# A decoder layer in fp32: the first group's opening by single tiles, and its context turned there

### What is the reference?

```
q, k, v = split(layernorm(x) @ w_qkv)                  # 16 heads of 128
x = x + softmax(q @ k.T / sqrt(128)) @ v @ w_o
kv = ctx[i] * ctx[j]                                   # 16 channels of 8 x 8, along the tokens
y = irfft(rfft(kv, 2 * L) * rfft(ssm_kernel, 2 * L))[:L] + kv * D
x = x + sum_i(y[i, j] * layernorm(x)[i])
x = x + layernorm(x) @ binarize(weight).T + bias
```

### What does the change do?

x of the first group is loaded as one tile, one tile and two tiles. The first head's q and k weights are loaded from ScalarE's queue instead of SyncE's. The first group's context is loaded right behind x, ahead of the other weights, instead of at head 5. The first two tiles have statistics, normalisation and transposes tile by tile, with the small copy in `ln_moments` left out. The warm-up of TensorE is 9 products of 128 columns in fp32 that start on the first constants, instead of 12 and 3 products of 512 columns. The context's two chunks are turned in the opening: chunk 0 into `bank_c` ahead of the first projection, chunk 1 into `bank_o0` within it, behind the second half's transposes, which move there too. ScalarE reads both after the second pair's v and output weights are split; the first group's places at heads 7 and 8 are empty.

```diff
-    USES = {"first": {**OWN, (6, 2): ("lin_w", 0)}, "middle": {**OWN, **FORMER}, "last": {**OWN_LAST, **FORMER}}
+    USES = {"first": {at: use for at, use in {**OWN, (6, 2): ("lin_w", 0)}.items() if use[0] != "ctx"}, "middle": {**OWN, **FORMER}, "last": {**OWN_LAST, **FORMER}}
...
+        first_ctx_bank = [bank_c, bank_o[0]]
...
-                    if h == 5 and kind == "first":
-                        sp.dma_start(ctx_sb[:, :, :], ctx_dram[0]).then_inc(ctx_loaded, 16)
...
-            load_x(0)
-            load_raw(0)
+            for b in range(2):
+                sp.dma_start(x_in[:, b], x_dram[0, :, b]).then_inc((first_tile_loaded, x_loaded[0])[b], 16)
+            sp.dma_start(x_in[:, 2:4], x_dram[0, :, 2:4]).then_inc(x_loaded[1], 16)
+            sp.dma_start(ctx_sb[:, :, :], ctx_dram[0]).then_inc(ctx_loaded, 16)
             load_prep(0)
...
+            def read_first_ctx():
+
+                act.wait_ge(first_ctx_turned, KC)
+                for c, src in enumerate(first_ctx_bank):
+                    last = nc.scalar.activation(ctx_T[:, c].rearrange("p h b i -> p b h i"),
+                                                src[:, :].rearrange("p (b h i) -> p b h i", b=NB, h=CH), ACT.Copy)
+                last.then_inc(first_ctx_read, 1)
...
                     if kind == "first" and t == 0:
                         prep_high(1)
+                        read_first_ctx()
...
+            for m in range(2):
+                act.dma_start(w_raw[:, 0, m], w_dram[m, :, :, 0:HD]).then_inc(w_loaded[0], 16)
             act.wait_ge(w_loaded[0], 32)
...
-            ln1_moments(0, 0)
-            ln1_moments(0, 1)
-            ln_normalise(0, 0, x_in, 0)
-            ln_normalise(0, 0, x_in, 1)
...
+            dve.wait_ge(first_tile_loaded, 16)
+            first_stats(0)
+            dve.wait_ge(x_loaded[0], 16)
+            first_stats(1).then_inc(ln_stats[0], 1)
+            first_moments(0)
+            dve.wait_ge(x_loaded[1], 16)
+            first_stats(2)
+            first_stats(3).then_inc(ln_stats[0], 1)
+            dve.wait_ge(ln_rstd[0], 1)
+            for b in range(2):
+                nc.vector.tensor_scalar(ln[:, b], x_in[:, b], mv[:, 0, b, 0:1], rstd[:, 0, b:b + 1], ALU.subtract,
+                                        ALU.mult).then_inc((first_tile_ready, ln_ready[0])[b], 1)
+            first_moments(1)
             dve.wait_ge(w_hi_ready, 1)
...
+            ln_normalise(0, 0, x_in, 1)
             xT_low(0)
             prep_low(0)
...
                         nc.tensor.matmul(bank_qk[m][:, t], w_lo[:, 0, m, c], xT_hi[:, c, t], start=False, stop=False)
+                transpose_second_half()
+                turn_first_ctx(1)
                 pe.wait_ge(xT_ready, 1)
...
+                if g == 0 and h == 0:
+                    pe.wait_ge(first_ctx_read, 1)
...
-                    nc.tensor.matmul(o[:, :], one_r[:, :].to_broadcast([P, P]),
-                                     one_r[:, :].to_broadcast([P, 512]), start=True, stop=True)
...
+                    nc.tensor.matmul(bank_s[:, 0:P], one[:, :].to_broadcast([P, P]), one[:, :].to_broadcast([P, P]),
+                                     start=True, stop=True)
...
+            def transpose_first_half():
+
+                for b in range(2):
+                    pe.wait_ge((first_tile_ready, ln_ready[0])[b], 1)
+                    for c in range(KC):
+                        last = nc.tensor.transpose(bank_v[:, (2 * c + b) * P:(2 * c + b + 1) * P],
+                                                   ln[:, b, c * P:(c + 1) * P], ident[:, :])
+                last.then_inc(xT_done, 1)
+
+            def turn_first_ctx(c):
+
+                transpose_chunk(first_ctx_bank[c], ctx_sb, c).then_inc(first_ctx_turned, 1)
...
+            pe.wait_ge(consts_ready, 1)
+            warm(9)
             pe.wait_ge(consts_ready, 4)
-            transpose_next_x(0, (12, 3))
+            transpose_first_half()
+            pe.wait_ge(ctx_loaded, 16)
+            turn_first_ctx(0)
             project_first_half()
```

More of the change, by code:

```diff
@@ L255, in decoder_layer @@
         tail_lin, tail_y = sem("tail_lin"), sem("tail_y")
+        first_tile_loaded, first_tile_ready = sem("first_tile_loaded"), sem("first_tile_ready")
+        first_ctx_turned, first_ctx_read = sem("first_ctx_turned"), sem("first_ctx_read")
         consts_ready, pad_zeroed, pad_ready = sem("consts_ready"), sem("pad_zeroed"), sem("pad_ready")
@@ L449, in group @@
                     if h == 10 and not last:
-                        sp.wait_ge(x_written, bank_turn(kind, g, ("ctx", 1)))
+                        if kind == "first":
+                            sp.wait_ge(first_ctx_turned, KC)
+                        else:
+                            sp.wait_ge(x_written, bank_turn(kind, g, ("ctx", 1)))
                         sp.dma_start(ctx_sb[:, :, :], ctx_dram[g + 1]).then_inc(ctx_loaded, 16)
@@ L518, in products @@
                 if q < 2:
-                    pool.wait_ge(x_read, bank_turn(kind, g, ("ctx", 1)))
+                    if kind == "first":
+                        pool.wait_ge(first_ctx_read, 1)
+                    else:
+                        pool.wait_ge(x_read, bank_turn(kind, g, ("ctx", 1)))
                     if q == 0 and kind != "first":
@@ L1172, in tail, with first_stats, first_moments @@
                 sum_y((3,), tile_lin[3], x2)
-            ln1_moments(0, 0)
-            ln1_moments(0, 1)
-            ln_normalise(0, 0, x_in, 0)
-            ln_normalise(0, 0, x_in, 1)
+            def first_stats(b):
+                return nc.vector.bn_stats(stats[:, 0, b], x_in[:, b])
+            def first_moments(s):
+                dve.wait_ge(ln_stats[0], s + 1)
+                for b in range(2 * s, 2 * s + 2):
+                    last = nc.vector.bn_aggr(mv[:, 0, b], stats[:, 0, b])
+                last.then_inc(ln_mv[0], 1)
+                dve.wait_ge(ln_mv[0], s + 1)
+                nc.vector.tensor_scalar(veps[:, 0, 2 * s:2 * s + 2], mv[:, 0, 2 * s:2 * s + 2, 1], EPS, None,
+                                        ALU.add).then_inc(ln_var[0], 1)
+            dve.wait_ge(first_tile_loaded, 16)
[11 more added lines that the diff above has]
+            first_moments(1)
             dve.wait_ge(w_hi_ready, 1)
@@ L1339, in output_product, with warm, transpose_next_x, transpose_second_half @@
                 last.then_inc(att_done, 1)
-            def warm(count, o=bank_s):
+            def warm(count):
                 for _ in range(count):
-                    nc.tensor.matmul(o[:, :], one_r[:, :].to_broadcast([P, P]),
-                                     one_r[:, :].to_broadcast([P, 512]), start=True, stop=True)
-            def transpose_next_x(g, warming=(0, 0)):
+                    nc.tensor.matmul(bank_s[:, 0:P], one[:, :].to_broadcast([P, P]), one[:, :].to_broadcast([P, P]),
+                                     start=True, stop=True)
+            def transpose_next_x(g):
                 for s in range(2):
-                    warm(warming[s])
                     pe.wait_ge(ln_ready[0], 2 * g + s + 1)
-                    after(pe, qk_ready[s], g * HEADS)
-                    transpose_half(s, o=xT_bank[g > 0][s]).then_inc(xT_done, 1)
+                    pe.wait_ge(qk_ready[s], g * HEADS)
+                    transpose_half(s, o=xT_bank[1][s]).then_inc(xT_done, 1)
+            def transpose_first_half():
[7 more added lines that the diff above has]
+                transpose_chunk(first_ctx_bank[c], ctx_sb, c).then_inc(first_ctx_turned, 1)
+            def transpose_second_half():
+                pe.wait_ge(ln_ready[0], 2)
+                transpose_half(1, o=bank_x).then_inc(xT_done, 1)
             def back_to_tokens(tiles, o=bank_x):
```

### Where does the old version spend its time?

One profiled execution on the slowest core, in us unless ns is written; L12 is line 12 of the kernel. 1 busy time (PEld: TensorE's weight loads), 2 busy tenths in 40 slices (PEclk: granted clock), 3 DMA queues, 4 the chain that ended last, 5 costly groups with the idle time before them and its releaser, 6 DMA issues.

```text
span 543.8 us, 10041 instructions
## 1 busy us (share of the span) xinstructions
PE 538.0 (99%) x3399; PEld 482.6 (89%) x3399; DVE 405.8 (75%) x779; ACT 350.6 (64%) x1029; POOL 136.1 (25%) x199
## 2 busy tenths in 40 slices
PE   8999999999999999999999999999999999999997
PEld 7888888888888888899888888899988889999996
DVE  5688667776777888865586899857557888885687
ACT  3777667777656656667666665757766666566723
POOL 3533386242110003533020002523201000352301
PEclk9999999999999999999999999999999999999999
DMA  8989983345224332237324232135422515336001
GB/s 257 285 253 279 299 281 106 111 146 160 70 78 136 98 97 69 79 98 213 119 67 137 77 117 78 47 122 167 134 61 75 169 59 151 85 121 193 1 2 40
DMA packets 61827, 69.81 MB, mean 128 GB/s; under 512 B 4496, under 2 KB 46928, under 8 KB 61776
## 3 DMA queue, kind: packets, MB, share of 16 engines
q1 hardware_dynamic: 61776, 69.17, 40.7%
HBM read 58.61 MB, written 14.74 MB: 135 GB/s over the span
## 4 chain that ended last, share of the span: by engine, by line
PE 94%; DVE 4%; ACT 1%; issue 1%; POOL 0%; ACTq 0%; POOLq 0%; DVEq 0%
PE bank_s L1302 10%; PE bank_v L1196 5%; PE bank_v L1198 5%; PE bank_v L1197 5%; PE bank_q L1198 5%; PE bank_q L1197 5%; PE bank_q L1196 5%; PE bank_o L1198 5%; PE bank_o L1196 5%; PE bank_o L1197 5%; PE bank_k L1196 5%; PE bank_k L1198 5%; PE bank_k L1197 5%; PE bank_c L1311 3%; PE bank_c L1313 3%; PE bank_x L1393 2%
## 5 line engine op out<-in xcount | busy, mean ns | idle before, releaser
L532 POOL TENSOR_TENSOR shared<-ctx_T 128x256 f32<-128x256 f32 (+7 forms) x128 | 71.5, 592 | 218.6 <-DVE ln L902 161.3
L622 ACT ACTIVATE probs<-bank_s,neg_max 128x128 f32<-128x128 f32 x256 | 90.4, 367 | 44.2 <-DVE neg_max L847 44.0
L640 ACT ACTIVATE vals_hi<-v_sb 128x512 fp32r<-128x512 f32 x63 | 39.8, 631 | 50.3 <-DVE v_sb L871 50.1
L871 DVE TENSOR_TENSOR v_sb<-bank_c,v_sb 128x512 f32<-128x512 f32 x64 | 44.0, 688 | 37.5 <-PE bank_c L1313 36.7
L863 DVE TENSOR_TENSOR probs_lo<-probs,probs_hi 128x512 fp32r<-128x512 f32 x64 | 48.5, 757 | 31.6 <-ACT probs_hi L630 31.4
L1196 PE MATMUL bank_o<-wo_hi,vals_hi 128*128 128x256 f32 x252 | 71.0, 282 | 0.0
L1198 PE MATMUL bank_o<-wo_hi,vals_lo 128*128 128x256 f32 x252 | 70.6, 280 | 0.0
L1197 PE MATMUL bank_o<-wo_lo,vals_hi 128*128 128x256 f32 x252 | 70.6, 280 | 0.0
L847 DVE TENSOR_REDUCE neg_max<-bank_s 128x4 f32<-128x512 f32 x64 | 44.1, 689 | 34.5 <-PE bank_s L1302 33.6
L1302 PEld LDWEIGHTS bank_s<-arena 128*128 128x128 f32 x512 | 65.4, 191 | 3.0
L1302 PE MATMUL bank_s<-arena 128*128 128x128 f32 x512 | 67.4, 274 | 0.0
(11 more groups left out here) (256 smaller groups left out, 1332.4 us busy)
## 6 DMA issues: line engine op xcount, KB each, us to landing
w_hi<-split_weights SPq DMA_DIRECT2D x52, 256.0 KB, 2.6
w_lo<-split_weights SPq DMA_DIRECT2D x52, 256.0 KB, 2.9
taps<-toeplitz_rows SPq DMA_DIRECT2D x56, 192.0 KB, 3.5
w_raw<-in_L_attn_w_qkv SPq DMA_DIRECT2D x32, 128.0 KB, 3.5
split_weights<-w_hi SPq DMA_DIRECT2D x16, 256.0 KB, 3.2
split_weights<-w_lo SPq DMA_DIRECT2D x16, 256.0 KB, 3.4
arena<-in_x SPq DMA_DIRECT2D x8, 256.0 KB, 4.5
shared<-in_L_attn_w_qkv SPq DMA_DIRECT2D x8, 256.0 KB, 4.2
```

The costliest lines, as they stand in the source:

```text
L532: last = nc.gpsimd.tensor_tensor(o, k_i, k_j, ALU.mult)
L622: last = nc.scalar.activation(probs[:, b], bank_s[:, b * SEQ:(b + 1) * SEQ], ACT.Exp, bias=neg_max[:, h % 2, b:b + 1], accum_out=row_sum[: ...
L640: nc.scalar.activation(vals_hi[:, :], v_sb[:, h % VBUF], ACT.Copy).then_inc(vals_hi_ready, 1)
L871: nc.vector.tensor_tensor(v, bank_c[:, :], v, ALU.mult).then_inc(vals_ready, 1)
```

### What were the times without the change?

| what | before |
|---|---|
| time, median of three runs | 545.43 us |
| time of the profiled execution | 545.55 us |
| span of the profiled execution | 543.8 us |
| PE busy | 538.0 us (99%) |
| DVE busy | 405.8 us (75%) |
| ACT busy | 350.6 us (64%) |
| POOL busy | 136.1 us (25%) |
| PE's share of the chain that ended last | 94% |
| PE busy in 0 to 8.90 us | 7.18 us |
| PE busy in 8.90 to 13.50 us | 4.59 us of 4.60 |
| PE busy in 13.50 to 60.00 us | 46.50 us of 46.50 |

### What was predicted before the run?

TensorE was taken to bound the kernel; 0.88 us leaving its stream at heads 7 and 8, plus v 0 to 0.3 us earlier, gave about 0.9 us saved: 544.5 us, within 543.5 to 546.0 us.

### Did it help?

Run time went up by 0.62%.

The changed kernel takes 548.64 us (median of six runs, 547.24 to 549.31) against 545.11 us for the kernel before (six runs, 544.73 to 545.48). The ratio is 1.0062, with a 95% interval of 1.0051 to 1.0072: slower by about 3.4 us. The profiled execution took 548.59 us with a span of 546.8 us, 3.0 us more than before.

The account below looks back on a forecast made before the run.

Parts of the forecast that it names:

- The bound: Whole kernel: TensorE sets the time, hardly pausing from its first projection at 8.94 us.
- what leaves the stream: Heads 7 and 8: two context chunks of four transposes, 0.44 us each, leave TensorE's full stream, freeing 0.88 us.
- the first transposes 0.6 us earlier: Opening: a warm-up ending near 5 us and weights arriving beside x start the first transposes about 0.6 us earlier.
- The step behind it: Opening: after the first transposes comes context chunk 0, then the first projection near 7.5 us.
- The half clock: Opening: TensorE idles after the shorter warm-up and runs at half speed, costing 2 to 3 us; slower by over 0.2%: chance 0.12.
- the likeliest case: Whole kernel: about 0.9 us saved, 544.5 us; within 0.2% of the kernel before, chance 0.51.
- The idle time that the prediction wanted to fill: Opening: TensorE still waits for x, the weights and their splits; the 0.88 us of context moves there.
- v's split: Opening: the split of v's weights comes about 1.5 us later, mostly won back; v counted 0 to 0.3 us earlier.

### Why was the prediction wrong?

**The bound was right, and so was what leaves the stream.** The prediction had TensorE set the time, and said that taking the context's two chunks of 0.44 us out of heads 7 and 8 frees 0.88 us. The delay against the kernel before falls from 3.61 us ahead of head 7 to 2.63 us behind head 8, so 0.98 us came back.

**The step that failed: the first transposes 0.6 us earlier, because the weights and the first tiles come sooner.** The weights did come 2.2 us sooner. But the first transposes started at 8.40 us where they had started at 7.21 us. In VectorE's program the statistics of x's second half stand ahead of the first normalisation, and that half landed at 7.17 us. It was issued 0.45 us later than before, shared the engines with the weights on the second queue and had 0.5 MB of context right behind it, and its transfer took 5.5 us for 2.8 to 2.9 us. With nothing issued behind it until it landed it took 3.6 us, and with the same loads behind it other executions took 4.2 to 4.8 us, so the half's lateness in this trace is partly that of one execution. The prediction read the first tiles' arrival and not the order of the operations behind it. With the two tiles normalised ahead of those statistics the transposes began at 6.21 us, and the kernel took 547.3 us for 548.6 us. The step behind it was short as well: from the first transposes over chunk 0 to the first projection it counted 0.9 us, but with full-speed products this took 1.22 us (8.33 to 9.55 us), as TensorE waits 0.34 us there for ScalarE to read the transposes.

**The half clock was kept out of the sum.** The prediction named it as the strongest way to the other side, at 2 to 3 us and 546.8 us, and left it out of the likeliest case. It happened, together with the late start, but not as a fall back: the products recorded ahead of the gap were slow to the last. The warm-up ends at 5.16 us, its 18 products at 0.23 us each; TensorE then does nothing for 3.24 us, and from 8.40 us until about 13 us a pair of projections takes 0.43 us instead of 0.24 us. The full clock is recorded from 12.82 us on, in the kernel before from 7.50 us on, behind 12 warm-up products in an unbroken row that take 0.46 us each where the three behind them take 0.22 us. The main cause of the measured loss, about half of it, is this opening at half clock: with 23 warm-up products in place of 9 and nothing else changed, the full clock comes at 5.13 us, the transposes begin at the same time, the second product of v starts 1.68 us earlier, and the ratio to the kernel before falls from 1.0062 (1.0051 to 1.0072) to 1.0030 (1.0020 to 1.0039). How much of that lies with the gap and how much with the end of the warm-up ahead of the full clock, this run does not separate. The Trainium skill, page "TensorE: Matmul & The Clock Gate", section "Part 1: The HAM clock gate", has 1.2 GHz as the default that activity lifts to 2.4 GHz. The traces agree: the 18 products of the short warm-up take 0.23 us each from the start, and the 46 of the long one take 7.38 us, which leaves 0.11 us for each of the 28 that the short one lacks.

**The sum as measured, at the second product of v.** The opening is 3.61 us longer, and three terms come to about that: 1.68 us of half clock, 1.1 to 1.2 us by which the first transposes start later, and 0.88 us of context turned here. The last comes back at heads 7 and 8, so by this sum moving the context was neutral in itself; no run changes it alone without moving other waits. From the first transposes on the opening of the changed kernel had no free time on TensorE; the free time that the kernel before had there held three warm-up products (0.66 us), which the change dropped. The idle time that the prediction wanted to fill lay ahead of the transposes, where the context had not landed either (8.5 us).

**v's split was expected to hold TensorE, and did not.** With TensorE so late, v's weights were ready; their split took 0.68 us. When the gap and the late start were both taken away it did hold TensorE, until 13.14 us.

**Undoing the context alone does not help.** With the context loaded and turned as before and the rest of the change kept, the kernel took 549.3 us, and with 16 warm-up products on top of that 549.4 us. In the profile of the first the granted clock was half from 8.74 to 12.16 us; in that of the second the clock was full from 6.93 us on, and VectorE needed 2.46 us for the second half's normalisation beside GpSimd's splits of the next head's weights, which came sooner without the context ahead of them. So the rest of the change loses as much without the context, in part by another way. Both profiles are of the fastest of four executions; what cost the others 1 to 3 us more is not known.

### What carries over to other kernels?

A shorter warm-up is only safe if its last products already take the short duration and the first real product comes right behind them: read both from the trace of the changed kernel, not from that of the kernel before. Work moved into an opening is free only where the engine idles and the work's data are already there. When loads are split into smaller pieces so that work can start earlier, the in-order programs behind them have to be reordered too, or the last piece still releases the first operation.

### What did the runs show of the hardware?

The granted clock in the profile's tables can read 1.00 over a stretch in which products take twice their time (0.43 us for a pair of projections at 11 to 12 us in the changed kernel); with the context back it read 0.50 at the same durations. The tables take off only clock that is recorded as withheld, and in all eight traces nothing is recorded ahead of the first full clock, while the products there are slow. The durations tell it, the column does not always.

How soon the full clock came differed between executions that had done the same until then. With nine warm-up products, which end at 5.2 us, it is recorded from 12.82 us in the changed kernel, from 13.27 us with the context's load held back, from 13.51 us with the two tiles normalised first, but from 5.33 us with the context back, where it fell to half at 8.74 us and came back at 12.16 us. With 14, 16 and 23 products it came at 4.79, 6.93 and 5.13 us, each time while they ran.

The same two-tile normalisation on VectorE took 0.74 us alone, 1.46 us with one of GpSimd's splits beside most of it, and 2.46 us beside two of them; v's split took 0.68 us alone, and beside one 1.55 us in the kernel before and 1.58 us with the gap and the late start removed. The Trainium skill, page "SBUF — State Buffer", section "SBUF: two separate sides", describes a port pair that VectorE and GpSimd lock against each other for a whole instruction in certain operations. The trace agrees with that: 2.46 us is little more than the two splits' 2.30 us.

The time from issue to landing of x's second half, 256 KB, was 5.5, 4.7, 4.8 and 4.2 us in four executions with the context right behind it, 4.0 and 4.2 us with weights behind it, and 3.6 us with nothing; in all of these two loads of weights stood on a second queue. In the kernel before, with weights behind it and no second queue, it was 2.8 to 2.9 us. Which of these differences is more than that of one execution to the next is not shown.
